# Expert weights loaded in 2 KB strips, with half of gate/up split from mid tile and down split ahead of h

**Profile.** How to read it: one execution, slowest core, us unless ns; L and a number is a source line. 1 busy time by engine, 2 the same in 40 slices (tenths; PEclk the granted TensorE clock), 3 DMA queues, 4 the chain that set the end, 5 groups by cost and what they waited for, 6 DMA issues and landing times.

```text
span 13609.1 us, 192445 instructions
## 1 busy us (share of the span) xinstructions
PE 13142.6 (97%) x59424; PEld 10914.0 (80%) x59425; DVE 5798.7 (43%) x6513; ACT 3143.2 (23%) x4072; POOL 6330.1 (47%) x6629
## 2 busy tenths in 40 slices
PE   8999995999999999999999999999898999999999
PEld 7888884888888888877888887877787888888887
DVE  6888785333333333343333333333334333333333
ACT  4444442111122111222122212222222112112111
POOL 5688886111444444444444444444444444444111
PEclk9999997999999999999999999999999999999999
DMA  3333333444444444455455545555555444444444
GB/s 120 118 115 111 115 115 91 135 128 127 113 114 110 103 107 104 115 146 127 98 114 132 115 97 127 125 135 142 141 115 159 98 97 114 97 97 103 128 128 120
DMA packets 876587, 1597.96 MB, mean 117 GB/s; under 512 B 169537, under 2 KB 518081, under 8 KB 850306
## 3 DMA queue, kind: packets, MB, share of 16 engines
q0 software_dynamic: 258560, 642.82, 23.1%
q1 hardware_dynamic: 134018, 600.31, 13.2%
q10 hardware_dynamic: 483840, 352.54, 10.4%
HBM read 995.66 MB, written 599.86 MB: 117 GB/s over the span
## 4 chain that ended last, share of the span: by engine, by line
PE 76%; DMA 2%; DVE 2%; issue 1%; ACT 1%; ACTq 0%; DVEq 0%; SPq 0%; POOL 0%
PE gps L1274 26%; PE ups L1274 26%; PE yps L1274 25%; DMA hsd<-hb 1%; DVE wlo L1199 1%; DMA hz<-hsd 1%; DMA raw<-in_w_gu_dram 0%; ACT whi L1143 0%; ACT xhi L1149 0%; DVE xlo L1199 0%; DVEq L991 0%; ACTq L1155 0%; DVE hp L1232 0%; ACTq L991 0%; DVE hb L1234 0%
## 5 line engine op out<-in xcount | busy, mean ns | idle before, releaser
L1112 POOL DMA_INDIRECT x2d<-yrow,yidx x544 | 945.7, 1738 | 3837.2 <-issue 1581.8
L1076 POOL DMA_INDIRECT xg<-xnd,xidx x2176 | 2156.7, 991 | 969.0 <-issue 473.2
L1199 DVE TENSOR_TENSOR xlo<-xt,xhi 128x1024 fp32r<-128x1024 f32 x672 | 822.5, 1224 | 3792.3 <-ACT xhi L1149 3792.3
L1274 PE MATMUL gps<-whi,xhi 128*128 128x512 f32 x5376 | 2098.2, 390 | 211.4 <-DVE xlo L1199 119.1
L1274 PE MATMUL ups<-whi,xhi 128*128 128x512 f32 x5376 | 2094.1, 390 | 0.0
L1274 PE MATMUL gps<-wlo,xhi 128*128 128x512 f32 x5376 | 2093.7, 389 | 0.0
L1274 PE MATMUL ups<-wlo,xhi 128*128 128x512 f32 x5376 | 2093.4, 389 | 0.0
L1274 PE MATMUL gps<-whi,xlo 128*128 128x512 f32 x5376 | 2093.3, 389 | 0.0
L1274 PE MATMUL ups<-whi,xlo 128*128 128x512 f32 x5376 | 2093.1, 389 | 0.0
L1274 PE MATMUL yps<-whi,hhi 128*128 128x512 f32 x5376 | 1667.6, 391 | 124.4 <-DVE wlo L1199 116.7
L1274 PE MATMUL yps<-wlo,hhi 128*128 128x512 f32 x5376 | 1662.3, 390 | 0.0
(11 more groups left out here) (149 smaller groups left out, 17382.3 us busy)
## 6 DMA issues: line engine op xcount, KB each, us to landing
hsd<-hb ACTq DMA_DIRECT2D x2688, 64.0 KB
hz<-hsd ACTq DMA_DIRECT2D x672, 256.0 KB, 2.7
raw<-in_w_gu_dram SPq DMA_DIRECT2D x136, 1024.0 KB, 7.2
raw<-in_w_dn_dram SPq DMA_DIRECT2D x68, 1024.0 KB, 6.9
xg<-xnd POOLq DMA_DIRECT2D x512, 128.0 KB
yrow<-x2d SPq DMA_DIRECT2D x128, 512.0 KB, 3.4
kT<-in_ctx_dram SPq DMA_DIRECT2D x64, 704.0 KB, 8.1
xg<-xnd,xidx POOLq DMA_INDIRECT x2176
```

Source lines behind the costliest of these rows:

```text
L1076: pool.indirect_dma_start(out=xg[i][:, q, :], out_offset=None, in_=quarters, in_offset=bass.IndirectOffsetOnAxis(ap=xidx[i][:, q:q + 1], a ...
L1112: pool.indirect_dma_start(out=acc, in_=yrow[i][:, :], in_offset=None, out_offset=bass.IndirectOffsetOnAxis(ap=yidx[i][:, 0:1], axis=0), co ...
L1199: return dve.tensor_tensor(dst, src, hi.bitcast(F32), ALU.subtract)
L1274: ins = pe.matmul(ps, rows, w[:, chunk, i * 512:(i + 1) * 512], start=first and n == 0, stop=last_one and n == 2)
```

**Starting point.**

| what | value |
|---|---|
| profiled execution, its own time | 13,610.97 us |
| its span | 13,609.1 us |
| mean granted TensorE clock | 0.986 |
| TensorE matmul busy | 13,142.6 us (97%) |
| VectorE, ScalarE busy | 5,798.7 us (43%), 3,143.2 us (23%) |
| first matmul of feed_forward | at about 2,367 us |
| one tile in the steady state | 16.32 us, of which down 5.44 us |
| DMA packets in all / under 8 KB | 876,587 / 850,306 |
| `hz<-hsd`, issue to landing | median 2.7 us |
| `raw` unit, issue to landing | median 7.1 us, longest 32.3 us |

**Computes.**

```python
x = x + xattn(ctx, ctx, layernorm(x), ssm_kernel, D)   # first stage, untouched by the change
def moe(h):                                  # h: 8192 tokens x 1024, after a layernorm
    scores = sigmoid(h @ router_w)           # 32 experts, 8 chosen for each token
    xs     = each token's row, once per chosen expert, sorted by expert
    gate   = ragged_dot(xs, w_gate)          # per expert 1024 x 512
    up     = ragged_dot(xs, w_up)            # per expert 1024 x 512
    down   = ragged_dot(silu(gate) * up, w_down)   # per expert 512 x 1024
    routed = weighted sum of each token's 8 rows
    shared = silu(h @ sw_gate) * (h @ sw_up) @ sw_down   # inner width 1024
    return routed + shared
x = x + moe(layernorm(x))
```

**Patch.** Weights are stored in memory so that each unit is four strips, each of 128 rows of 512 floats, and a load moves 2 KB rows in place of 8 KB rows. TensorE also signals after the fourth of a tile's eight gate/up chunks (`gu_half`); on this signal ScalarE and VectorE split units 0 and 1 of a new expert, and units 2 and 3 at the old place. The split of the new down weights moves ahead of the split of h, on both engines.

```diff
+STRIP = 512
+STRIPS = 2 * (2 * I) // STRIP
-def load_weights(sp, raw, w_ld, gate_up, down, before_unit):
-    for q in range(GU):
+def load_weights(sp, raw, w_ld, A, e, before_unit):
+    for q in range(UNITS):
         before_unit(q)
-        sp.dma_start(raw[:, 2 * q:2 * q + 2, :], gate_up[:, 2 * q:2 * q + 2, :]).then_inc(w_ld[q], 16)
...
+        unit = A["w_gu"][bass.ds(e * GU + q, 1)] if q < GU else A["w_dn"][bass.ds(e * DN + q - GU, 1)]
+        sp.dma_start(raw[:, 2 * q:2 * q + 2, :].rearrange("p k (h x) -> p (k h) x", x=STRIP),
+                     unit.rearrange("o j p x -> p (o j) x")).then_inc(w_ld[q], 16)
 # ScalarE, in tile()
                 if c.on(1):
+                    new_weights(act, c, 1, lambda e: (act.wait_ge(gu_half, t + 1), split_gu(e, range(GU // 2))))
                     x_high(c.n(1))
...
                 if c.on(1):
-                    new_weights(act, c, 1, split_gu)
+                    new_weights(act, c, 1, lambda e: split_gu(e, range(GU // 2, GU)))
...
                     collect_h(t, c.slot())
+                    new_weights(act, c, 0, lambda e: (wait(act, down_mm, t), split_dn(e)))
                     act.wait_ge(h_ld, 16 * (t + 1))
                     wait(act, down_mm, t)
                     act.activation(hhi ... ACT.Copy).then_inc(h_hi, 1)
-                    new_weights(act, c, 0, lambda e: (wait(act, down_mm, t), split_dn(e)))
 # VectorE, in tile()
                 if c.on(1):
+                    new_weights(dve, c, 1, lambda e: (dve.wait_ge(gu_half, t + 1), split_gu(e, range(GU // 2))))
                     x_low(c.n(1))
...
-                    new_weights(dve, c, 1, split_gu)
+                    new_weights(dve, c, 1, lambda e: split_gu(e, range(GU // 2, GU)))
...
                 if c.on():
+                    new_weights(dve, c, 0, split_dn)
                     dve.wait_ge(h_hi, t + 1)
                     low(hlo ...).then_inc(h_lo, 1)
-                    new_weights(dve, c, 0, split_dn)
 # TensorE
                         last = three(xhi[:, m, :], xlo[:, m, :], m, (gps[:, :], ups[:, :]), m == 0, m == KX - 1)
+                        if m == KX // 2 - 1:
+                            last.then_inc(gu_half, 1)
 # host
 def blocks_of_rows(w, chunks):
     e, _, n = w.shape
-    return w.reshape(e, QUADS, chunks, SQ, n).transpose(0, 1, 3, 2, 4).reshape(e, P, chunks, n)
+    rows = w.reshape(e, QUADS, chunks, SQ, n).transpose(0, 2, 1, 3, 4)
+    return rows.reshape(e * chunks // 2, 2, P, n // STRIP, STRIP).transpose(0, 1, 3, 2, 4)\
+        .reshape(e * chunks // 2, STRIPS, P, STRIP)
```

More of the change, by code:

```diff
@@ L843, in _ @@
             sp.dma_start(con[:, :], A["con"]).then_inc(con_ld, 16)
-            load_weights(sp, keep["raw"], keep["w_ld"], *expert_weights(A, 0), lambda unit: None)
+            load_weights(sp, keep["raw"], keep["w_ld"], A, 0, lambda unit: None)
             sp.wait_ge(tab_ready, 1)
@@ L982, in feed_forward @@
         pool_turns = sem("pool_turns2")
-        gu_mm, down_mm = sem("gu_mm"), sem("down_mm")
+        gu_half, gu_mm, down_mm = sem("gu_half"), sem("gu_mm"), sem("down_mm")
         x_turned, h_turned, h_st, h_ld = sem("x_turned"), sem("h_turned"), sem("h_st"), sem("h_ld")
@@ L1037, in sums @@
                     store(NTILE - 2 + i, i)
-            load_weights(sp, raw, w_ld, *expert_weights(A, 1), before_unit(1))
+            load_weights(sp, raw, w_ld, A, 1, before_unit(1))
             sums(store_half, half_st)
             with sp.Fori(2, NE) as e:
-                load_weights(sp, raw, w_ld, *expert_weights(A, e), before_unit(e))
+                load_weights(sp, raw, w_ld, A, e, before_unit(e))
             for i in range(2):
@@ L1132, in _, with split_gu @@
         def _(act):
-            def split_gu(e):
-                for q in range(GU):
+            def split_gu(e, units=range(GU)):
+                for q in units:
                     act.wait_ge(w_ld[q], 16 * (e + 1))
```

**After the run.** New time over old: 0.9979, so close to no change.

The kernel after takes 13,583.97 us against 13,610.21 us for the kernel before in the same comparison: ratio 0.9979, 95% interval 0.9973 to 0.9985. It is faster, by 26 us where 170 were forecast, and outside the forecast range. Its profiled execution has a span of 13,586.7 us and a mean granted clock of 0.986; matmuls are busy 13,165.5 us, 22.9 us more than before for the same 59,424 of them.

The account below looks back on a forecast made before the run. TensorE sets the end from about 2,367 us on, with 205.1 us of waits for newly split weights. Savings of 60 before gate and up, 85 before down and 25 in slow matmuls sum to 170 us: 13,440 us, range 13,395 to 13,530.

Parts of the forecast that it names:

- some 205 us of waits at expert changes: TensorE's waits for newly split weights: 88.4 us before gate and up, 116.7 us before down, 205.1 us in all.
- 60 of 88.4 us: Before gate and up: splitting two units beside the tile's second half removes about 60 us of TensorE's waits.
- start-up and small experts in a row: Before gate and up: waits expected to remain; the load waits, 48.0 us on ScalarE in all, partly get earlier.
- 85 of 116.7 us: Before down: 2 KB strips and the reordered split remove about 85 us of TensorE's waits.
- seven crowded trips at single-tile experts: h through memory before down: 2 KB strips cut the crowded trip to a third or half, inside 16.3 us.
- the case that strips don't shorten the trip: Old expert's last h needs 20 us, misses 16.3 at 33 switches; about 13,850 us; slower by over 0.2%: 0.03.
- the shadow of h's trip: Before down: splits queued behind h, 1.92 and 2.30 us, move into the time of its trip, hiding 4.2 us.
- 25 us of slow matmuls: TensorE behind waits: 24 matmuls take 8.17 us where 5.44 is usual; fewer waits remove some 25 us.

**Why the prediction was wrong.**

**The main cause.** The kernel became 26 us faster and not 170, because the next expert's weight loads crowd the old expert's last h on its trip through memory, at changes where no wait was forecast, and because of what those waits bring with them. The signal in mid tile frees the weight buffer earlier. So at one ordinary change the next expert's loads start 0.8 us after the old expert's last gate/up matmul, where they began 7.0 us after it. The two legs of h's trip then take 4.64 + 6.29 us, where 1.79 + 2.70 us is usual, and the down matmuls wait for it. At twenty changes this makes 47.8 us of new waits. With the signal left out they are 1.1 us, and that kernel takes 13,553.14 us, 31 us less (ratios to the kernel before 0.9953 against 0.9979). With each unit's load cut to a quarter they are none, and the full change takes 13,470.63 us.

That last time is 113 us below the kernel after and inside the forecast range, so the loads' bytes account for most of the 144 us that are missing. Not all of it is the crowded h: the waits before gate and up fell by 39.7 us too, most of it in three waits for loads, and matmuls were busy 31.8 us less.

The gain that is there came from the strips: put alone into the kernel before, they give 13,584.56 us, ratio 0.9976, the same as the whole change. The new order of splits (the signal, and the down split ahead of h) is worth 36 us over the old one with quarter loads, and nothing with full loads.

**What bounds the kernel.** The prediction said that TensorE sets the end and that some 205 us of waits at expert changes were there to be won. This was right. Between 2,400 and 13,000 us the single waits sum to 208.1 us before and 165.4 us after.

**Gate and up.** The signal was to take away 60 of 88.4 us, by splitting half of the new weights beside the old tile's second half; it took 22.0. The mechanism was right: the short waits, mostly of 1.5 to 1.7 us, thirty of them with 46.0 us, fell to nine with 16.3 us. The term was too large: 28.4 us were left for start-up and small experts in a row, but three waits there made 42.5 us, and they became 50.1 us. TensorE waits for loads at these places. The first half of the new split now stands on ScalarE and VectorE ahead of the old tile's h, and waits for its load: the profile names `hp` as the releaser. Without the signal the three are 34.6 us.

**Down, the step that failed.** Strips and the earlier down split were to take away 85 of 116.7 us; 17.7 went. The seven crowded trips at single-tile experts did shrink as forecast: the leg to memory, 14.1 to 15.6 us before, took 7.4 to 7.9 us, and the seven waits fell from 105.7 to 32.6 us in sum. What the sum left out were the waits at all other changes, 66.4 us (99.0 less 32.6) where they had been 11.0 (116.7 less 105.7). The prediction had named their mechanism, loads ahead of the old expert's last h, but only for the case that strips don't shorten the trip, and so gave it nothing in the likely case. It comes to 1.2 to 4.7 us at twenty changes even with the strips. For the case without strips the prediction had 13,850 us; the new order with rows of 8 KB took 13,653.21 us, as h misses its time by less than 5 us at those changes and not by 10.

**The split of down weights ahead of h.** Its 4.2 us were to go into the shadow of h's trip. This was half right. Added to the strips alone it gives 31 us (13,553.14 us). But it starts only when the first leg has landed and the second is issued, so only the second leg shades it. Where that leg takes its usual 2.7 us, h's low part ends up behind two units of weights: even with quarter loads this makes waits of up to 1.2 us at ordinary changes, and of 2.6 to 3.4 us on the h of seven single-tile experts.

**Slow matmuls.** With fewer waits, 25 us of slow matmuls were to go. The sign was wrong: matmuls were busy 22.9 us longer. A few long waits became many waits of 2 to 5 us, and most of these have slow matmuls behind them. After the wait of 2.9 us the 24 down matmuls took 7.24 us in place of 5.60. In the trace, the granted clock over the eight microseconds behind it has a mean of 0.79 (columns: stretch, us, busy time of each engine, PEclk, DMA share, GB/s):

```profile
4394.00:4402.00 8.00, 7.76 (x28) 6.30 (x29) 4.33 (x6) 1.69 (x3) 3.23 (x5) 0.79 0.48 122
```

So part of the stretch ran at the lower level of the two, 1.2 GHz, and part at 2.4 GHz. The Trainium skill, in "TensorE: Matmul & The Clock Gate" (section "Part 1: The HAM clock gate"), says that the throttled state is the default and that activity releases it. The trace agrees with that sentence: 0.50 was granted in the kernel before from 6,268 to 6,278 us, with no matmul at all, and 1.00 again from 6,288 us on.

**The account.** Single waits fell by 42.7 us, slow matmuls took 22.9 us back, and the start of the stage is 2.5 us earlier: 22.3 us, against 22.4 us between the two spans.

**What to carry to other kernels.**

A signal that frees a buffer earlier also starts its refill earlier: look which small, latency-bound transfer the refill will now meet, and price the trip crowded, at every change and not only where it was already long. Before a total of waits is divided by its count, list the single waits, since a few long ones can have another cause. Where a small transfer on the path shares the DMA engines with a bulk load, the bulk load's row size is a lever of its own, and here it gave the whole gain alone.

**What the runs showed of the hardware.**

- The row size of one queue's bulk load can set the latency of another's small transfers. At single-tile experts, the leg of h to memory, which goes in 512-byte pieces, took 15.0 to 15.7 us beside 8 KB rows and 7.4 to 7.9 us beside 2 KB rows, with the same bytes loaded. With a quarter of the bytes in 2 KB rows it still took 5.3 to 7.3 us. The median landing time of a gate/up load of 1 MB rose only from 7.3 to 8.2 us. At ordinary changes the row size made little difference to this leg, and 2 KB rows shortened the way back by at most 2.7 us. The Trainium skill, in "DMA: Bandwidth & Descriptors" (section "Queues, rings and completion order"), says that each DMA engine takes turns between the queues, a whole packet from one before the next. The times at single-tile experts fit this, if a smaller row ahead of each piece of h makes a shorter trip; no run here shows the order of single packets.
- A wait of 2 us can already cost nearly as much again, but need not. In the kernel after, 24 down matmuls took 5.75 us behind a wait of 1.29 us, 7.35 us behind one of 2.01 us and 8.27 us behind one of 3.82 us, where 5.60 us is usual. Of the twenty-four waits of 2 us or more before down, twenty had 7.2 to 8.6 us behind them, and four, of 2.08 to 2.81 us, had 5.72 to 5.75 us.
- Holding loads back is not neutral: with them held until the third unit was split, the kernel lost the whole gain (13,610.38 us, ratio 0.9996). The next h met them instead, with a leg to memory of 6.80 us and a wait of 4.62 us at one change.
